# h2 transposes in block 6 and one per three weight tiles, int32 buffers in the order they come free, and the last half product by token tiles, in a LayerNorm, attention-like and quantized FFN kernel on 8 cores

### What is the reference?

```python
# x: (16, 2048, 2048) f32; B, C: 1024 states; wq_*: int32 values 0..255, HID = 5632
x = x + _L0_attn_ref(_layernorm(x), B, C, D)
x = x + _L0_ffn_ref(_layernorm(x), wq_gate, s_gate, wq_up, s_up, wq_down, s_down)

def _L0_attn_ref(x, B, C, D):
    state = jnp.tanh(jnp.einsum('bsd,nd->bsn', x, B))
    return jnp.einsum('bsn,dn->bsd', state, C) + D * x

def _L0_ffn_ref(x, wq_gate, s_gate, wq_up, s_up, wq_down, s_down):
    def _qlinear(x, wq, scale):
        W = (wq.astype(jnp.float32) - 128.0) * scale[:, None]
        return jnp.einsum('bsd,hd->bsh', x, W)
    gate = _silu(_qlinear(x, wq_gate, s_gate))
    return _qlinear(gate * _qlinear(x, wq_up, s_up), wq_down, s_down)
```

### Which lines change?

- The loop over blocks stops its stores one block earlier; block 6's stores of x1 and h2 are written out with the eight transposes of pass 0's h2 between them, two at a time.
- The stores of block 7's x1 move behind the loads n = 15, 19, 39 and 43 of the gate and up weights.
- In window 0 of pass 0 ScalarE converts all four tiles of window 2 after the three copies out of PSUM.
- Weight tile j of pass 0's down product goes to `LQD[j % 3]`, and the first three of these loads wait for one product of the last window each, in place of all its seven.
- In passes 1 and 2 the next pass's h2 transposes stand at tiles 48, 51, ..., 69 (before: 50, 52, ..., 64), the first four behind tile 39 in place of tile 43, and VectorE reads M7's second half before the T sums.
- In pass 3 the second half of M6 runs token tile by token tile, from `RTR` buffers for tiles 71 to 76, and VectorE finishes each tile by itself (`finish_last`) where GpSimd had done the last add.

```diff
@@ -281,6 +282,9 @@
                 i = (j - 4) % 8
                 return (RTR[i][:].rearrange("p (b x) -> p b x", b=2), wt_in[i],
                         16 * (5 * (p - 1) + (j - 4) // 8 + 1))
+            if p == NPASS - 1 and j >= 71:
+                return (RTR[j - 71][:].rearrange("p (b x) -> p b x", b=2), wt_in[j - 71],
+                        16 * (5 * p + 1))
             i, n = (j - 44) % 5, (j - 44) // 5
             view = GA[:, 3, 4 * i:4 * i + 4, :] if i < 3 else GB[:, 3, 4 * (i - 3):4 * (i - 3) + 4, :]
             return (view.rearrange("p (b a) x -> p b (a x)", b=2), wq_in[i],
@@ -366,11 +370,15 @@
             e.dma_start(out=LQ[n % NLQ][:], in_=(wui if q % 2 else wgi)[q // 2, j]).then_inc(
                 lq_in[n % NLQ], 16)
 
+        def wait_x_left(e, lo, hi):
+
+            for gi in range(lo, hi):
+                e.wait_ge(x1_out[gi % NX], x_val(gi))
+            e.wait_ge(ln2_applied, hi)
+
         def wait_x_tiles_left(e):
 
-            for gi in range(4 * LASTB - 6, 4 * LASTB):
-                e.wait_ge(x1_out[gi % NX], x_val(gi))
-            e.wait_ge(ln2_applied, 4 * LASTB)
+            wait_x_left(e, 4 * LASTB - 6, 4 * LASTB)
 
         def sync_program(e):
             def load_b(n):
@@ -430,6 +438,8 @@
                 elif j == 44:
                     e.wait_ge(g_sum, 12 * p)
                     e.wait_ge(m_done, bank_done(p, M4, 1, 3))
+                elif p == NPASS - 1 and j >= 71:
+                    e.wait_ge(m_done, w_done(p, 43))
                 elif j >= 49:
                     e.wait_ge(m_done, w_done(p, j - 5))
                 view, landed, val = w_buffer(p, j)
@@ -461,36 +471,53 @@
             for b in range(1, LASTB):
                 for t in range(4):
                     transpose_h1(e, 4 * (b + 1) + t)
+                if b == LASTB - 1:
+                    break
                 for g in range(4):
                     if g > 0:
                         store_h2(4 * b + g - 1)
                     store_x1(b, g)
                 store_h2(4 * b + 3)
 
-            wait_x_tiles_left(e)
-            for g in range(GT):
-                e.wait_ge(h2_out[g % 2], h2_val(g))
-                load_h2(0, g)
-            for n in range(NLQ, 2 * NLQ):
+
+            first = 4 * (LASTB - 1)
+            store_x1(LASTB - 1, 0)
+            store_x1(LASTB - 1, 1)
+            store_h2(first)
+            wait_x_left(e, first - 1, first + 1)
+            e.wait_ge(h2_out[0], h2_val(GT - 2))
+            e.wait_ge(h2_out[1], h2_val(GT - 1))
+            load_h2(0, 0)
+            load_h2(0, 1)
+            store_x1(LASTB - 1, 2)
+            store_h2(first + 1)
+            load_h2(0, 2)
+            load_h2(0, 3)
+            store_x1(LASTB - 1, 3)
+            store_h2(first + 2)
+            wait_x_left(e, first + 1, first + 3)
+            load_h2(0, 4)
+            load_h2(0, 5)
+            store_h2(first + 3)
+            load_h2(0, 6)
+            load_h2(0, 7)
+            for n in range(NLQ, 4 * NQ):
                 load_lq(e, n)
-            for g in range(3):
-                store_x1(LASTB, g)
-            for n in range(2 * NLQ, 4 * NQ):
-                load_lq(e, n)
-                if n == 3 * NLQ - 1:
-                    store_x1(LASTB, 3)
+                if n in (15, 19, 39, 43):
+                    store_x1(LASTB, (15, 19, 39, 43).index(n))
                 if n in (4 * 5 + 3, 4 * 6 + 3, 4 * 7 + 3, 4 * 8 + 3):
                     store_h2(4 * LASTB + n // 4 - 5)
             e.wait_ge(converted, 4 * NQ)
             for j in range(2):
                 e.dma_start(out=LQF[j][:], in_=wdi[j]).then_inc(lqf_in[j], 16)
-            e.wait_ge(product_done, 7 * NQ)
             for j in range(2, 5):
-                e.dma_start(out=LQD[j - 2][:], in_=wdi[j]).then_inc(lqd_in[j - 2], 16)
+
+                e.wait_ge(product_done, 7 * (NQ - 1) + 2 * j - 3)
+                e.dma_start(out=LQD[j % 3][:], in_=wdi[j]).then_inc(lqd_in[j % 3], 16)
             e.wait_ge(h2_out[0], h2_val(NT - 2))
             e.wait_ge(h2_out[1], h2_val(NT - 1))
             for j in range(5, ND):
-                i = (j - 2) % 3
+                i = j % 3
                 e.wait_ge(d_converted, j - 2)
                 e.dma_start(out=LQD[i][:], in_=wdi[j]).then_inc(lqd_in[i], 16)
                 if j in range(14, 14 + 3 * GT, 3):
@@ -524,9 +551,10 @@
                         continue
                     if j == 11:
                         load_pair(NQ * (p + 1) + 1)
-                    if j in range(50, 50 + 2 * GT, 2):
-                        e.wait_ge(m_done, w_done(p, 43))
-                        load_h2(p + 1, (j - 50) // 2)
+                    if j in range(48, 48 + 3 * GT, 3):
+                        g = (j - 48) // 3
+                        e.wait_ge(m_done, w_done(p, 39 if g < 4 else 43))
+                        load_h2(p + 1, g)
                     if j == 55:
                         e.wait_ge(y_added, NYP * p + 16)
                         load_pair(NQ * (p + 1))
@@ -707,14 +735,14 @@
                     for b in range(4):
                         e.wait_ge(y_out[b], 64 * p)
                 e.activation(TA[q % 2][:], PS[:, bank + 1, :], AF.Identity).then_inc(v6_copied, 1)
-                if p == 0 and q + 2 < NQ:
+                if p == 0 and 0 < q and q + 2 < NQ:
                     convert(q + 2, 0)
 
                 e.wait_ge(product_done, 7 * q + 2)
                 if q > 0:
                     e.wait_ge(u3_done, q)
                 e.activation(TB[:], PS[:, bank, :], AF.Identity).then_inc(p1_copied, 1)
-                if p == 0 and q + 2 < NQ:
+                if p == 0 and 0 < q and q + 2 < NQ:
                     convert(q + 2, 1)
 
                 e.wait_ge(product_done, 7 * q + 3)
@@ -724,6 +752,9 @@
                     e.wait_ge(mul_c2, q // 2)
                 e.activation(TDC[:, 1, :], PS[:, bank + 2, :], AF.Identity).then_inc(z5_copied, 1)
                 if p == 0 and q + 2 < NQ:
+                    if q == 0:
+                        convert(q + 2, 0)
+                        convert(q + 2, 1)
                     convert(q + 2, 2)
                 if m == 0:
                     if q == 0:
@@ -938,8 +969,8 @@
                     e.wait_ge(lqf_in[j], 16)
                     src = LQF[j]
                 else:
-                    e.wait_ge(lqd_in[(j - 2) % 3], 16 * ((j - 2) // 3 + 1))
-                    src = LQD[(j - 2) % 3]
+                    e.wait_ge(lqd_in[j % 3], 16 * ((j - 2) // 3 + 1))
+                    src = LQD[j % 3]
                 if before is None:
                     e.wait_ge(product_done, 7 * (NQ - 2 + j // 2))
                     k = NQ - 3 + j // 2
@@ -1110,6 +1141,26 @@
                     e.wait_ge(k_updated, k_val(p, k, u, t))
                     e.tensor_tensor(tiles[i][:], tiles[i][:], SDP[u][:], ALU.mult).then_inc(
                         y_scaled, 1)
+
+            def finish_last(p):
+
+                e.wait_ge(k_updated, k_val(p, M1, 1, 3))
+                for t in range(4):
+                    y = NYP * (p + 1) - 4 + t
+                    buf, landed, stored, val = y_buffer(y)
+                    k1 = K1[4 + t]
+                    if t == 0:
+                        e.wait_ge(sd_in[1], 16 * (3 * p + 2))
+                    e.tensor_tensor(k1[:], k1[:], SDP[1][:], ALU.mult).then_inc(y_part, 1)
+                    e.wait_ge(landed, val)
+                    e.wait_ge(y_part, 3 * t + 1)
+                    e.tensor_tensor(buf[:], k1[:], buf[:], ALU.add).then_inc(y_part, 1)
+                    e.wait_ge(m_done, bank_done(p, M6, 1, t))
+                    e.wait_ge(y_part, 3 * t + 2)
+                    e.tensor_tensor(k1[:], PS[:, 4 + t, :], SDP[1][:], ALU.mult).then_inc(y_part, 1)
+                    e.wait_ge(y_part, 3 * t + 3)
+                    e.wait_ge(y_added, y)
+                    e.tensor_tensor(buf[:], k1[:], buf[:], ALU.add).then_inc(y_added, 1)
 
             def image_sum(m):
 
@@ -1139,19 +1190,21 @@
                 read_m1(p, 0)
                 read_m1(p, 1)
                 read_last(p, M7, 0, K2, k_val(p, M4, 0, 3))
+                read_last(p, M7, 1, K2, k_val(p, M4, 1, 3))
                 if p + 1 < NPASS:
                     t1_sum(p + 1)
                     t2_sum(p + 1)
                     t3_sum(p + 1)
                     t4_sum(p + 1)
-                read_last(p, M7, 1, K2, k_val(p, M4, 1, 3))
-                if p + 1 < NPASS:
                     e.wait_ge(y_added, NYP * p + 20)
                     s1_sum(NQ * (p + 1))
                     s2_sum(NQ * (p + 1))
                     s3_sum(NQ * (p + 1))
                 read_last(p, M6, 0, K1, k_val(p, M1, 0, 3))
-                read_last(p, M6, 1, K1, k_val(p, M1, 1, 3))
+                if p + 1 < NPASS:
+                    read_last(p, M6, 1, K1, k_val(p, M1, 1, 3))
+                else:
+                    finish_last(p)
 
             def first_evacs(lo, hi):
```

(34 more changed lines are left out.)

### Where does the old version spend its time?

The page is one execution under the profiler, slowest core; times in us unless marked ns, Lnnn a source line. Parts: engine busy times, 40 slices in busy tenths (PEclk is TensorE's granted clock), DMA queues, the critical chain, the costliest instruction groups (busy, mean ns, idle before and its releaser), DMA issues.

```text
span 3843.2 us, 51362 instructions; the slowest of 8 cores (3797.0 to 3843.2 us)
## 1 busy us (share of the span) xinstructions
PE 3706.6 (96%) x17136; PEld 1678.3 (44%) x17136; DVE 2023.1 (53%) x3062; ACT 888.2 (23%) x1161; POOL 691.3 (18%) x730
## 2 busy tenths in 40 slices
PE   7699989999999899999999999999999999999998
PEld 3344434444444344444444444444444444444443
DVE  7555536555532247776534365555442655555333
ACT  2233335555510002222210022222100122222000
POOL 5877810000013211110001100000011100000112
PEclk9899999999999999999999999999999999999999
DMA  9577699888889976764256922222468522222656
GB/s 318 156 202 234 181 238 285 260 260 261 263 287 243 268 258 223 255 235 162 101 174 205 259 102 85 86 88 87 148 214 205 189 88 88 88 88 95 210 174 196
DMA packets 321696, 726.41 MB, mean 189 GB/s; under 512 B 137632, under 2 KB 137632, under 8 KB 282912
## 3 DMA queue, kind: packets, MB, share of 16 engines
q1 hardware_dynamic: 260096, 537.45, 45.8%
q10 hardware_dynamic: 39168, 87.62, 7.8%
q0 software_dynamic: 22176, 98.06, 7.2%
HBM read 511.75 MB, written 181.93 MB: 180 GB/s over the span
## 4 chain that ended last, share of the span: by engine, by line
PE 81%; POOL 5%; issue 4%; SPq 4%; DMA 3%; DVE 3%; ACT 0%; POOLq 0%; ACTq 0%; DVEq 0%
PE PS L1499 55%; PE PS L1614 18%; PE PS L1568 5%; SPq L400 3%; DVE BNS L792 2%; POOL TD L1290 2%; POOL XT L1299 2%; DMA LQD<-wdi 2%; PE PS L1477 2%; DMA LQ<-wgi 1%; PE PS L1490 1%; DMA GA<-w_img 1%; POOL RSTDT L1315 0%; SPq L437 0%; DVE BNA L794 0%
## 5 line engine op out<-in xcount | busy, mean ns | idle before, releaser
L1499 PE MATMUL PS<-TR,BB 128*128 128x512 f16 x2816 | 666.8, 380 | 12.7 <-ACT TB L716 12.7
L1499 PE MATMUL PS<-TR,SB 128*128 128x512 f16 x2816 | 665.2, 379 | 5.0 <-ACT TA L709 5.0
L1499 PE MATMUL PS<-T,SB 128*128 128x512 f16 x2816 | 665.2, 379 | 2.1 <-DVE T L881 2.1
L709 ACT ACTIVATE TA<-PS 128x512 f32<-128x512 f32 x176 | 104.9, 596 | 1447.2 <-PE PS L1499 1117.0
L1499 PEld LDWEIGHTS PS<-TR,BB 128*128 128x128 f16 x2816 | 275.8, 98 | 346.1 <-issue 14.8
L1499 PEld LDWEIGHTS PS<-TR,SB 128*128 128x128 f16 x2816 | 275.2, 98 | 338.6 <-issue 7.7
L1499 PEld LDWEIGHTS PS<-T,SB 128*128 128x128 f16 x2816 | 275.5, 98 | 334.6 <-issue 2.9
L1349 POOL TENSOR_TENSOR TMP<-TMPB,TMP 128x512 f32<-128x512 f32 x48 | 69.6, 1482 | 1615.7 <-DVE TMPB L1057 1615.7
L974 DVE TENSOR_TENSOR TA<-TA,TB 128x512 f32<-128x512 f32 x176 | 123.9, 704 | 405.3 <-ACT TB L716 405.3
L1499 PE MATMUL PS<-T,BB 128*128 128x512 f16 x1408 | 332.6, 379 | 0.0
L1490 PE MATMUL PS<-WC,SFM 128*128 128x512 bf16 x1024 | 230.7, 387 | 40.0 <-DVE XT L824 25.9
(11 more groups left out here) (114 smaller groups left out, 4050.5 us busy)
## 6 DMA issues: line engine op xcount, KB each, us to landing
BB<-gu_img SPq DMA_DIRECT2D x132, 1024.0 KB, 4.9
RTR<-w_img SPq DMA_DIRECT2D x120, 512.0 KB, 4.7
LQ<-wui SPq DMA_DIRECT2D x88, 512.0 KB, 5.4
gu_img<-BB POOLq DMA_DIRECT2D x44, 1024.0 KB, 8.8
LQ<-wgi SPq DMA_DIRECT2D x84, 512.0 KB, 7.5
LQD<-wdi SPq DMA_DIRECT2D x42, 1024.0 KB, 13.9
x_d<-XT SPq DMA_DIRECT2D x32, 1024.0 KB, 6.7
GA<-w_img SPq DMA_DIRECT2D x63, 512.0 KB, 6.2
```

What stands on the lines that cost most here:

```text
L1499: mm = e.matmul(PS[:, bank, :], weights[:, c * 128:(c + 1) * 128], tokens(c), start=(first and c == 0), stop=(c == 7), skip_group_check=no ...
```

### How long did it take before?

| | |
|---|---|
| device time, median of 3 runs | 3842.39 us (3839.65 to 3852.84) |
| profiled execution: its own time | 3844.77 us |
| profiled execution: span of the slowest core (core 1) | 3843.2 us |
| spans of the 8 cores | 3797.0 to 3843.2 us |
| granted TensorE clock, mean of each core | 0.986 to 0.991 |
| TensorE busy | 3706.6 us (96%) |
| VectorE / ScalarE / GpSimd busy | 2023.1 / 888.2 / 691.3 us |
| bytes moved | 726.41 MB, mean 189 GB/s |
| chain of waits: TensorE / GpSimd / SyncE's queue / DMA | 81% / 5% / 4% / 3% of the span |

### Faster or slower?

The kernel now needs 0.94% less time.

The kernel after takes 3810.23 us (median of five executions; the three lowest lie from 3805.88 to 3810.23) where the kernel before takes 3842.39. The ratio is 0.9906, with a 95% interval of 0.988 to 0.9933, so about 36 us (26 to 46) are gone; the medians differ by 32.2. The profiled execution's slowest core, core 0, has a span of 3808.7 us; the cores lie between 3777.7 and 3808.7 us.

A forecast was written before the change was run, and what follows sets the result against it. TensorE was taken to bound the kernel, busy for 3706.6 of 3843.2 us, so only its idle time could be won: 15 + 7 + 13 + 5 = 40 us, giving 3802 us, range 3786 to 3818.

The forecast's parts named there:

- Start of pass 0: Start of pass 0: earlier transposes, later x1 stores and copies before conversions take back 15 us, little waits included.
- Pass 0's down product: Pass 0's down product, TensorE idle 11.6 us: three 1 MB loads start up to one window earlier, 7 us back.
- Passes 1 and 2: Near the h2 transposes of passes 1 and 2: spread over three weight tiles each, begun four tiles sooner, 13 of 17 us back.
- The end: After the last matmuls: by token tiles only the last tile's scale and add remain, 5 us back.
- The way in which it could have ended slower: Block 6: transposes delay h2 stores, squares and block 7's tanh, about 5 us lost on each of eight; 3865 us.

### Why was the prediction right in sum and wrong in its terms?

The forecast was 3802 us by a sum of 40 us, in four terms; the medians moved by 32, to 3810. That it came so close is in part luck: on the mean of the eight cores the four terms measured 10.6, 0.0, 2.0 and 12.9 us, 25.5 together, and not one was within 4 us of its forecast. The kernel is timed by its slowest core, which had had longer waits than the mean and gained more. The main cause of the measured gain is in two places. The 18.3 us behind the last matmul became 5.4, since GpSimd, whose closing drain alone takes 9.2 us, no longer does the last adds, and VectorE ends each token tile by itself. And pass 0's gate and up stage fell from 546.9 to 536.3 us, since the weight loads for the third window of pass 0 (window 2) no longer come right behind the h2 transposes and the stores of x1: the first of them landed 3.3 to 6.2 us after its issue, before 16.7 to 23.4. With nothing changed in the kernel before but the last half product, by token tiles and ended by VectorE, the stretch behind the last matmul was 5.5 us; with nothing changed but SyncE's order, the transposes in block 6 and the x1 stores behind later loads, the stage took 538.0 (cores 0 to 3).

Point by point, on the mean of the cores:

- Start of pass 0, "15 us back, little waits beside it included": 10.6 us, from transposes that leave the queue earlier, x1 stores behind more loads, and ScalarE's copies ahead of its conversions. That late loads make TensorE wait for the copy out of PSUM into TB was right; the size was read from the slowest core. Core 1 waited 12.65 us for that copy, the eight cores 7.3 to 13.2, and core 1's stage did fall by 14.2 us (550.1 to 535.9). The forecast named the time for which the transposes hold the queue (37.26 us), but the loads went out only 4 us earlier on the mean; 15 us were gained between issue and landing, on DMA engines that were full before (a share of 1.11 from 515 to 535 us on core 1, 0.76 after). Of the causes that the forecast put side by side, the queue's order brought nearly all: with ScalarE's order alone changed the stage took 548.8 and 545.8 us on two cores and the wait came back one window later.
- Pass 0's down product, "7 us back" for three loads that start a window earlier: 0.0 us. The step that failed is that a head start lasts. It was there, and of about the 8 us that the forecast gave the loads: tile 2 was converted 10.8 us ahead of its matmuls on the six cores after whose matmul records are whole, and 1.6 to 5.8 us on the same six before. (The 8 us were called DMA time; at the 262 GB/s of that stretch before, three 1 MB loads are 12 us.) But VectorE takes the conversion of tile 13 only behind the eight scalings of the first output columns, which wait for TensorE to finish tile 10. Tile 13 was converted 11.3 us ahead of its matmuls on each of these cores, before and after, whatever the head start had been, though its bytes had landed 18 to 26 us before VectorE turned to it. The long waits come at tile 27 or 30, behind h2 transposes that hold SyncE's queue for up to 32.6 us, so that the weight loads behind them go out 3.4 to 18.7 us late; with plain copies in their place none was over 0.4 us late, and the stage took 303.7 to 303.9 us on all cores, 10 less than the mean of 313.8. With the old buffer order and the old waits put back it took 310.2.

The timeline of VectorE on core 1 of the kernel before, and then on core 0 of the kernel after, shows the reset: the last conversion before the scalings, the first scalings, and the next conversions.

```profile
1145.20 1.23 DVE L950 TENSOR_SCALAR RING<-LQD 128x2048 bf16<-128x2048 int32 x1 [4.34 <-DMA LQD<-wdi]
1161.01 1.42 DVE L1271 TENSOR_TENSOR TMP<-PS,SDP 128x512 f32<-128x512 f32 x2 [14.59 <-PE PS L1568]
...
1167.60 5.99 DVE L950 TENSOR_SCALAR RING<-LQD 128x2048 bf16<-128x2048 int32 x3
```

```profile
1132.62 1.23 DVE L981 TENSOR_SCALAR RING<-LQD 128x2048 bf16<-128x2048 int32 x1 [5.41 <-DMA LQD<-wdi]
1146.67 1.42 DVE L1324 TENSOR_TENSOR TMP<-PS,SDP 128x512 f32<-128x512 f32 x2 [12.82 <-PE PS L1621]
...
1153.25 5.99 DVE L981 TENSOR_SCALAR RING<-LQD 128x2048 bf16<-128x2048 int32 x3
```

VectorE idles 14.59 and 12.82 us for TensorE while the next tiles lie in their buffers.

- Passes 1 and 2, "13 of 17 us back": 2.0 us on the mean (271.2 and 272.7 became 271.8 and 270.1), 7 on core 1. The 17 us were the slowest core's; the two stages take 265.9 us where TensorE waits for nothing, and the mean lay 5.3 and 6.8 us over that, so that there were 12 to win. The step that failed is that transposes spread over three weight tiles each fit in. The wait moved in place of going: before, TensorE's waits of over 1 us ended 199 to 208 and 229 to 238 us into the stage; after, 233 to 237 and 243 to 251 us, behind the last of the transposes, which now come later. The eighth ends 238 us into pass 1's down stage on core 0 (12.7 us of issue from 2155.2). With the old places put back the waits ended at 205 to 210 and 228 to 238 us again. That the transposes meet the traffic of the finished output rows there fits the timeline, but is not shown. With plain copies both stages took 265.7 to 265.9 us on all cores.
- The end, "5 us back": 12.9. The step that failed is that the 9.4 us between the last add and the end, "store and close", were taken as fixed. The last store had landed 2.1 us after the last add; the rest was the closing drain of GpSimd's program, which took until 9.24 us after that add and no longer counts once GpSimd ends early. A wait put on GpSimd until the last add brought the 5.4 us back to 12.1. The other 6.2 us, from 18.3 to 12.1, are the term that was forecast, at 5. The change has a price that the forecast left out: pass 3's down stage grew by 0.5 us, and by up to 2.7 on the mean in other profiles with this part, since its last weight tiles are needed sooner.
- The way in which it could have ended slower, transposes that drag and hold up block 7's tanh, did not come: two transposes took 6.3 to 10.0 us of issue in block 6, and the blocks took 536.2 us against 539.2. Its figure does not follow from its terms either: 5 us lost on each of eight transposes are 40, which gives 3882 us, and 3865 only if 17 are won elsewhere.

Three terms too large by 22 us together, one of them worth nothing, met one too small by 8. The Trainium skill, in "DMA: Bandwidth & Descriptors", section "Issuing engines are not separate DMA queues", says that DMAs of all issuing engines end on the same 16 DMA engines and interleave there. By that, new places in one queue take no work from the DMA engines, and the trace agrees: the share was 1.09 before and 1.06 after in pass 0's down product, and the stage's length did not change. Its section "Latency and other measured facts" gives DMA transposes by themselves 261 GB/s in one case, which no run here shows; the mixed traffic of that stretch moved 254 GB/s with them and 314 with plain copies.

### What carries over to other kernels?

Look at which engine finishes last, its closing drain included: on GpSimd it ended 9.2 us after the engine's last operation here, 7 us after the last store had landed, so let GpSimd end early and give the last operations to another engine. A head start in a chain of buffers is worth only what is left at the next point where some engine in the chain has to wait for the end of the chain; find that point before counting the gain. Where loads behind DMA transposes are late and the DMA engines are full, moving the transposes a little shifted the wait; what took it away here was plain copies in their place, or a stretch with spare DMA time such as block 6. When a load is late, look at both its issue and its landing: at the start of pass 0 the time was lost between the two, in pass 0's down product ahead of the issue. And take a stage's wait as the mean of the cores, not from the slowest, when all are near each other.

### What did the runs show of the hardware that was not expected?

- GpSimd's closing drain ended 9.24 us after its last operation on all cores before and after, and took 9.21 us on all cores when the engine's last operation had ended 11 to 15 us earlier; VectorE's ended 0.05 us after its last operation.
- In the kernel after a DMA transpose of 512 KB held SyncE's queue for 2.1 to 8.4 us in block 6, for 2.7 to 16.5 us in the down products of passes 1 and 2, and for 9.9 to 32.6 us in pass 0's down product, where the DMA share was over 1. A plain copy of the same bytes held it for 0.3 to 1.4 us in the three down products. With the 24 plain copies the kernel moved the same 726.41 MB in 275,232 DMA packets, with the transposes in 321,696.
- After a wait of 12.65 us at the start of pass 0 TensorE's next eight matmuls took 3.49 us where eight at the full level took 1.89: the granted clock was 0.77 in that stretch, full level 2.4 GHz and low level 1.2. With the wait gone the granted clock there was 1.00, so that this wait cost some 1.6 us more than its length.
